# A selective scan's states: B applied by a transposing product with a diagonal operand, C broadcast and multiplied in place, states summed in PSUM

## The chip, the cores and the metric

The kernel runs on one core of a Trainium2 chip. The metric is the device time of one execution in microseconds; the profile covers one execution, in which the core's span and the granted clock of TensorE are also recorded.

## What is computed

The layer has three parts: an S4 kernel for 8 sequences of 256 channels by 256 taps, a Mamba block over the 257 rows of each sequence (the first is the class token), and a mixture of experts over all rows. The change touches the Mamba block. Cut to what matters, per sequence, with 512 inner channels `d` and 16 states `n`:

```python
xc = silu(conv(x_inner) + conv_b)          # four taps
x_dbl = xc @ x_proj_w.T                    # one dt column, 16 of B, 16 of C
dt = softplus(x_dbl[..., :1] @ dt_proj_w.T + dt_proj_b)
dA  = exp(einsum('bld,dn->bldn', dt, A))
dBx = einsum('bld,bln,bld->bldn', dt, Bs, xc)
def step(h, inp):                          # over the 256 positions t
    dA_t, dBx_t, C_t = inp
    h = dA_t * h + dBx_t
    return (h, einsum('bdn,bn->bd', h, C_t))
y = (ys + D * xc) * silu(z)
o = y @ out_proj_w.T + residual            # then a layer norm, gamma, beta
```

## The kernel before

The program has three stages, one behind the other: `states` (S4, to 105.7 us of the span), `mamba`, and the mixture of experts. All data are float32. In `mamba` a group is one sequence (8 groups, `g`), and each group has 16 steps, `n`. Channels are four blocks `k` of 128 partitions; time is two blocks `c` of 128.

A step of before is one state of all 512 channels. `bx_of` (L716, GpSimd, POOL) multiplies `dtxt` (dt times xc, time on the partitions) by B, a scalar of each partition there. `to_channels` (L1183, TensorE, PE) turns it back to channels with eight 128x128 transposes. `da_of` (L828, ScalarE, ACT) makes the four decays. `scan_of` (L981, VectorE, DVE) runs four scans of 256 positions into `hs`. `to_time` (L1196) turns `hs` to time again with eight transposes, so that C is a scalar of a partition; then `add_of` (L994, DVE) adds the product with C to `yt`, for time block 0 in 15 steps and for block 1 in 4, and `cy_of` with `yp_of` (ACT and POOL) does block 1 in the steps of `APART`. At a group's end `yt` is transposed to channels (L1317), gated (`yg`), multiplied by `wout` (L1325, "out") and normed (`o`, `h1`, `xt`).

Each engine runs its own queue in program order. `steps` (L590) writes it: in step n first the engine's `scan` part, then `finish` of the group before (output side), then `project` of the group after (input side: `xn`, `xin`, convolution, `xd`, `dtv`, `dt`, `dtx`, `dtxt`). The hand-written table `TURNS` says in which step each piece stands on each engine. Engines meet by semaphores: `scanned` is raised twice a step by the scans, `bt_ready` twice by TensorE. Groups overlap: while group g is scanned, g-1 is finished and g+1 is projected, so the steady piece is one period of 16 steps, run six times between the first group (no `finish`) and the last (no `project`).

In the profile a float32 transpose of 128x128 has one matmul record, and a float32 product has two: `out` is 8 matmuls in the code (2 time blocks by 4 channel blocks) and 16 records in the trace; one unit of `inproj` is 4 matmuls and 8 records.

## Time and profile before

| | before |
|---|---|
| median of 3 runs | 1051.1 us (1049.33 to 1053.96) |
| the profiled execution | 1054.05 us, its span 1052.2 us |
| mean granted TensorE clock | 0.903 |
| busy share: VectorE, TensorE, GpSimd, ScalarE | 81%, 74%, 65%, 49% |
| the stretch of the 512 scans | 151.9 to 727.2 us |

Busy time is the union of an engine's instructions; a matmul record's duration holds its latency, so that the cost of one in a row of many is read from the time of the whole row divided by its count. The granted clock is in parts of 2.4 GHz: 1.00 is the upper level and 0.50 the lower (1.2 GHz). Names on the left of an arrow are written, those on its right read.

### The profile page before, as it was taken

What the parts mean: (1) busy time and instruction counts of PE and PEld (TensorE: products, weight loads), DVE (VectorE), ACT (ScalarE), POOL (GpSimd) and SP (SyncE); (2) the same over time, 40 slices, a digit from 0 to 9 for tenths busy, and PEclk for the clock granted to TensorE, in tenths of its full rate; (3) what the DMA queues carried; (4) which work ended last, traced back from release to release, by engine and by line L of the source; (5) the groups of instructions that cost most, each with busy time, mean ns of one, the idle gap of its engine ahead of it and who ended that gap; (6) DMA issues with size and microseconds to landing.
All of it is one profiled execution on the core that took longest, in us unless ns stands there. A gap on an engine that the chain in (4) does not pass through costs nothing. (4 is left out here: it accounts for less than half of the span.)

```text
span 1052.2 us, 18953 instructions
## 1 busy us (share of the span) xinstructions
PE 777.7 (74%) x5998; PEld 701.2 (67%) x5998; DVE 850.4 (81%) x1468; ACT 511.1 (49%) x1145; POOL 678.9 (65%) x729
## 2 busy tenths in 40 slices
PE   0545547777787786687696778666249999999998
PEld 0545336666676675576585667565139999999998
DVE  7996249999999999999999999998685565565652
ACT  2101267755765666656566566743005443354431
POOL 4863135775876965967858768773246677787773
PEclk9999969898897898997897997988659999999999
DMA  4011101000001001001001000000213423433311
GB/s 140 1 42 42 41 1 31 1 1 24 29 1 40 14 2 51 1 1 51 2 10 40 0 10 30 2 20 1 100 30 126 125 87 122 143 87 131 109 56 29
DMA packets 36563, 46.68 MB, mean 44 GB/s; under 512 B 14118, under 2 KB 27324, under 8 KB 36226
## 3 DMA queue, kind: packets, MB, share of 16 engines
q1 hardware_dynamic: 28994, 32.94, 9.7%
q0 software_dynamic: 6912, 12.66, 4.0%
q8 instruction: 36, 0.59, 0.2%
q14 instruction: 45, 0.37, 0.1%
q10 hardware_dynamic: 576, 0.13, 0.1%
HBM read 33.57 MB, written 11.81 MB: 43 GB/s over the span
## 5 line engine op out<-in xcount | busy, mean ns | idle before, releaser
L988 DVE TENSOR_TENSOR_SCAN hs<-da,h,bank 128x256 f32<-128x256 f32 x512 | 338.9, 720 | 9.8 <-PE bank L1192 6.8
L1210 PE MATMUL bank<-ident,hs 128*128 128x128 f32 x1024 | 165.2, 310 | 111.8 <-DVE yt L1003 108.6
L1210 PEld LDWEIGHTS bank<-ident,hs 128*128 128x128 f32 x1024 | 132.6, 159 | 141.5 <-DVE hs L988 117.4
L835 ACT ACTIVATE da<-dt,neg_a 128x256 f32<-128x256 f32 x512 | 216.7, 503 | 8.6 <-issue 8.5
L724 POOL TENSOR_SCALAR bx<-dtxt,bc 128x512 f32<-128x512 f32 x256 | 185.8, 742 | 10.6 <-ACT dtxt L943 8.6
L1192 PE MATMUL bank<-ident,bx 128*128 128x128 f32 x1024 | 158.3, 307 | 3.9 <-POOL bx L724 3.9
L1192 PEld LDWEIGHTS bank<-ident,bx 128*128 128x128 f32 x1024 | 139.9, 162 | 6.5 <-issue 3.8
L1789 PE MATMUL bank<-w2s,hts 128*112 128x256 f32 x1152 | 139.3, 281 | 0.0
L1789 PEld LDWEIGHTS bank<-w2s,hts 128*112 128x112 f32 x1152 | 135.4, 175 | 0.1
L1774 PE MATMUL bank<-xes,w1s 128*128 128x306 f32 (+1 forms) x768 | 117.0, 314 | 5.2 <-DVE xes L1615 5.2
L1774 PEld LDWEIGHTS bank<-xes,w1s 128*128 128x128 f32 x768 | 115.6, 192 | 5.5 <-issue 5.5
L732 POOL TENSOR_TENSOR yp<-yp,cy 128x512 f32<-128x512 f32 x80 | 103.2, 1290 | 19.8 <-ACT cy L854 19.8
L1003 DVE SCALAR_TENSOR_TENSOR yt<-bank,bc,yt 128x512 f32<-128x512 f32 x152 | 107.6, 724 | 3.7 <-PE bank L1210 3.6
L854 ACT ACTIVATE cy<-bank,bc 128x512 f32<-128x512 f32 x80 | 54.8, 685 | 103.0 <-PE bank L1210 103.0
L1636 DVE TENSOR_TENSOR hts<-ht,hts 128x336 fp32r<-128x336 f32 (+1 forms) x128 | 75.5, 620 | 29.8 <-ACT ht L1487 29.1
L1486 ACT ACTIVATE hts<-bank 128x336 fp32r<-128x336 f32 (+1 forms) x128 | 56.4, 441 | 65.2 <-PE bank L1774 58.5
L1713 POOL DMA_INDIRECT out<-eo,idx x48 | 50.6, 1055 | 52.9 <-DVE eo L1647 46.4
L1647 DVE SCALAR_TENSOR_TENSOR eo<-bank,wslot,acc 112x256 f32<-112x256 f32 x48 | 23.0, 482 | 70.7 <-PE bank L1789 54.2
L1700 POOL DMA_INDIRECT xr<-xt_scr,idx x48 | 52.4, 1091 | 29.0 <-issue 27.2
L1030 DVE SCALAR_TENSOR_TENSOR cv<-xin,par,cv 128x256 f32<-128x256 f32 x96 | 60.5, 670 | 12.6 <-POOL cv L758 11.5
L1244 PE MATMUL bank<-xnt,win 128*128 128x256 f32 x256 | 66.8, 407 | 3.1 <-ACT xin L886 1.8
L1707 POOL DMA_INDIRECT acc<-out,idx x48 | 58.5, 1219 | 13.5 <-issue 13.5
(257 smaller groups left out, 1154.9 us busy)
## 6 DMA issues: line engine op xcount, KB each, us to landing
w<-in_c_fc SPq DMA_DIRECT2D x8, 1024.0 KB, 5.4
w<-in_c_proj SPq DMA_DIRECT2D x8, 1024.0 KB
k_scr<-k_sb SPq DMA_DIRECT2D x8, 256.0 KB, 2.5
x_res<-xn SPq DMA_DIRECT2D x8, 256.0 KB, 2.3
k_res<-k_in SPq DMA_DIRECT2D x8, 256.0 KB, 2.3
out<-h SPq DMA_DIRECT2D x8, 256.0 KB, 2.5
xt_scr<-xt SPq DMA_DIRECT2D x8, 256.0 KB, 2.3
k_in<-k_scr SPq DMA_DIRECT2D x60, 32.0 KB, 2.2
```

Of the source, the lines that this page charges most:

```text
L724: g_.tensor_scalar(bx[:, n % 4, c, :], dtxt[:, s, c, :], bc[:, s, c, n + 1:n + 2], 1.0, ALU.mult, ALU.mult).then_inc(bx_ready, 1)
L732: g_.tensor_tensor(yp[:, s, :], yp[:, s, :], cy[:, i % 2, :], ALU.add).then_inc(yp_added, 1)
L835: ins = a(da[:, n % 4, k, :], dt[:, s, k, :], ACT.Exp, scale=neg_a[:, k, n:n + 1])
L988: ins = v.tensor_tensor_scan(hs[:, n % 2, k, :], da[:, n % 4, k, :], bank[2 * (n % 2) + k // 2][:, (k % 2) * GT:(k % 2 + 1) * GT], h0[:, k ...
L1003: v.scalar_tensor_tensor(yt[:, s, c, :], bank[4 + c][:, :], scale, yt[:, s, c, :], ALU.mult, ALU.add)\
L1030: ins = v.scalar_tensor_tensor(cv[:, k, :], xin[:, k, 1 + tap:1 + tap + GT], conv_w[:, k, tap:tap + 1], cv[:, k, :], ALU.mult, ALU.add)
L1192: last = nc.tensor.transpose(b[:, i * GT + c * P:i * GT + (c + 1) * P], bx[:, n % 4, c, k * P:(k + 1) * P], ident[:, :])
L1210: last = nc.tensor.transpose(bank[4 + c][:, k * P:(k + 1) * P], hs[:, n % 2, k, c * P:(c + 1) * P], ident[:, :])
L1244: last = mm(P_BANK[:, i * GT:(i + 1) * GT], win[:, j, cols], xnt[:, j, :], start=(j == 0), stop=(j == KL - 1))
L1636: v.tensor_tensor(hts[:, 1, f, HALVES[h]], ht[:, i % 4, 0:n], hts[:, 0, f, HALVES[h]], ALU.subtract)\
L1774: last = mm(bank[2 + i % 4][:, 0:n], w1s[:, w, j, f * P:(f + 1) * P], xes[:, x, j, HALVES[h]], start=(step == 0), stop=(step == len(produc ...
L1789: product = mm(bank[6 + m % 2][0:SLOT_P, 0:L], hts[:, x, f, m * SLOT_P:(m + 1) * SLOT_P], w2s[:, w, f, :], start=(step == 0), stop=(step = ...
```

## The change

A step of after is a pair of states p = n // 2 for half of the channels (blocks 2kk and 2kk+1, kk = n % 2): still four scans a step and 64 a group.

- B: `db_of` (ACT) scales the 128x128 identity by B, one diagonal tile for each state and time block (two small activations a step). `spread` (PE) multiplies the `dtxt` block by these diagonals, four float32 matmuls of 256 columns a step, which transposes and applies B at once. `bx_of` is gone.
- C: `spread_c` (DMA queue of SP) writes the 16 rows of C to DRAM and reads them back broadcast to all partitions, in quarters of four states, into `cb`. `scale_of` (POOL) multiplies `hs` in place, one 128x1024 operation a step, which waits for the scans of that step.
- The sum over states: `sum_of` (PE) multiplies the identity by `hs`, two float32 matmuls of 512 columns a step, into `Y_BANK`, three steps later (`LAG`). `to_time`, `add_of`, `cy_of`, `yp_of`, the merge and the transposes of `yt` are gone; the gate reads `Y_BANK`.
- `hs` has four buffers instead of two. In `TURNS` `out` moves from step 4 to 6 on PE, the gate from 3 to 5 on POOL, `h1` from 6 to 9 (its first two operations, now `ln`, to 8), `o` from 5 to 6, `xt` from 8 to 11 and `dt` from 10 to 11 on DVE. In the first group `dtxt` of the first channel half no longer waits for the second.

```diff
-            bx = sa("bx", [P, 4, CH, DI])
...
-            hs = sa("hs", [P, 2, KD, GT])
...
+            db = sa("db", [P, 4, CH, 2 * P])
+            cb = sa("cb", [P, NS, GT])
+            da = sa("da", [P, 4, 2, 2, GT])
+            hs = sa("hs", [P, 4, 2, 2, GT])
...
+            Y_BANK, P_BANK, T_BANK = (bank[4], bank[5]), bank[6], bank[7]
...
-                pool=dict(rstdp=1, tap0=(3, 4), one_u=9, rel=9, dtx=11, merge=1, gate=3, rstd2=6, h1=6, rstd3=7),
+                pe=dict(xnt=1, inproj=(2, 3, 4, 5), xd=5, dtv=(6, 7), bc=9, dtxt=(13, 14), out=6, xtt=12, logit=13))
+            LAG = 3
...
+                def spread_c(g, s, quarter):
+                    if quarter == 0:
+                        sp.wait_ge(pu_took, NPU * g + pu_index("xd", g) + 1)
+                        sp.dma_start(c_scr[s], xdt[1 + NS:XD, :]).then_inc(c_written, 16)
+                        sp.wait_ge(c_written, 16 * (g + 1))
+                    states = slice(4 * quarter, 4 * quarter + 4)
+                    wait(sp, scaled, NS * (g - 1) + 4 * quarter + 4)
+                    apart(sp)
+                    sp.dma_start(cb[:, states, :], c_scr[s:s + 1, states, :].broadcast_to([P, 4, GT])).then_inc(cb_in[quarter], 16)
...
+                def scale_of(g, s, n):
                     it = g * NS + n
...
+                    if n % 4 == 0:
+                        pool.wait_ge(cb_in[n // 4], 16 * (g + 1))
+                        apart(pool)
+                    pool.wait_ge(scanned, 2 * (it + 1))
+                    p = n // 2
+                    c_of = cb[:, 2 * p:2 * p + 2, :].unsqueeze(2).broadcast_to([P, 2, 2, GT])
+                    g_.tensor_tensor(hs[:, n % 4, :, :, :], hs[:, n % 4, :, :, :], c_of, ALU.mult).then_inc(scaled, 1)
                 def scan(g, s, n, first, last):
...
+                    if n >= 1:
+                        scale_of(g, s, n - 1)
                     elif not first:
...
+                        scale_of(g - 1, 1 - s, NS - 1)
...
                     if n == turn["gate"] and not at_end(g):
...
+                        pool.wait_ge(gate_in, 2 * g + 2)
                         g_.tensor_tensor(yg[:, :, :], yg[:, :, :], zs[:, s, :, :], ALU.mult).then_inc(gated, 1)
-                    if n == turn["h1"] and not at_end(g):
+                    if n == turn["ln"] and not at_end(g):
                         pool.wait_ge(ln2_ready, g + 1)
...
                         chained(g_.tensor_tensor(o[:, :, :], o[:, :, :], ln_bc[:, 0:1, :].broadcast_to([P, CH, L]), ALU.mult), 2 * g + 1)
                         chained(g_.tensor_tensor(o[:, :, :], o[:, :, :], ln_bc[:, 1:2, :].broadcast_to([P, CH, L]), ALU.add), 2 * g + 2)
+                    if n == turn["h1"] and not at_end(g):
+                        pool.wait_ge(copied_k, 16 * (g + 1))
                         g_.tensor_tensor(h1[:, :, :], o[:, :, :], k_res[:, s, :, :], ALU.add).then_inc(h1_ready, 1)
...
                 def da_of(g, s, n):
                     it = g * NS + n
+                    p, kk = n // 2, n % 2
+                    if at_front(g) and n == 0:
+                        act.wait_ge(dve_front, 3)
+                    elif n < 2:
                         act.wait_ge(dt_ready, g + 1)
...
+                    for i in range(2):
+                        k = 2 * kk + i
+                        wait(act, scanned, 2 * (it - 4) + i + 1)
+                        for m in range(2):
+                            ins = a(da[:, n % 4, m, i, :], dt[:, s, k, :], ACT.Exp, scale=neg_a[:, k, 2 * p + m:2 * p + m + 1])
+                        ins.then_inc(da_ready, 1)
+                def db_of(g, s, j):
+                    p, c = j // 2, j % 2
+                    if j == 0:
+                        act.wait_ge(pu_took, NPU * g + pu_index("bc", g) + 1)
+                        apart(act)
+                    wait(act, bt_ready, 2 * (g * NS + 2 * (p - 4) + 2))
+                    for m in range(2):
+                        ins = a(db[:, p % 4, c, m * P:(m + 1) * P], ident[:, :], ACT.Copy, scale=bc[:, s, c, 1 + 2 * p + m:2 + 2 * p + m])
+                    ins.then_inc(db_ready, 1)
                 def scan(g, s, n, first, last):
                     if n < NS - 1:
                         da_of(g, s, n + 1)
                     elif not last:
                         da_of(g + 1, 1 - s, 0)
+                    if n < NS - 4:
+                        db_of(g, s, n + 4)
+                    elif not last:
+                        db_of(g + 1, 1 - s, n + 4 - NS)
...
                 def scan_of(g, s, n):
                     it = g * NS + n
-                    wait(dve, ht_ready, 2 * (it - 1))
...
+                    p, kk = n // 2, n % 2
+                    wait(dve, summed, it - 3)
+                    for i in range(2):
+                        k = 2 * kk + i
+                        dve.wait_ge(bt_ready, 2 * it + i + 1)
+                        dve.wait_ge(da_ready, 2 * it + i + 1)
+                        for m in range(2):
+                            ins = v.tensor_tensor_scan(hs[:, n % 4, m, i, :], da[:, n % 4, m, i, :],
+                                                       bank[2 * (n % 2) + i][:, m * GT:(m + 1) * GT],
+                                                       h0[:, k, 2 * p + m:2 * p + m + 1], ALU.mult, ALU.add)
+                        ins.then_inc(scanned, 1)
...
+                def spread(g, s, n):
+                    p, kk = n // 2, n % 2
                     it = g * NS + n
+                    if kk == 0:
+                        pe.wait_ge(db_ready, 2 * (NS // 2 * g + p + 1))
+                    if n < 2:
+                        pe.wait_ge(pu_took, NPU * g + pu_index(f"dtxt{kk}", g) + 1)
+                    for i in range(2):
+                        k = 2 * kk + i
+                        wait(pe, scanned, 2 * (it - 2) + i + 1)
+                        b = bank[2 * (n % 2) + i].rearrange("p (m t) -> p m t", m=2)
+                        for c in range(CH):
+                            last = mm(b[:, :, c * P:(c + 1) * P], dtxt[:, s, c, k * P:(k + 1) * P], db[:, p % 4, c, :], start=True, stop=True)
                         last.then_inc(bt_ready, 1)
...
+                def sum_of(g, s, n):
+                    p, kk = n // 2, n % 2
+                    if p == 0:
+                        wait(pe, gate_in, 2 * (g - 1) + kk + 1)
+                    pe.wait_ge(scaled, g * NS + n + 1)
+                    for m in range(2):
+                        last = mm(Y_BANK[kk][:, :], ident[:, :], hs[:, n % 4, m, :, :].rearrange("p i t -> p (i t)"),
+                                  start=(p == 0 and m == 0), stop=(p == NS // 2 - 1 and m == 1))
+                    last.then_inc(summed, 1)
                 def scan(g, s, n, first, last):
...
+                    if n < NS - 1:
+                        spread(g, s, n + 1)
+                    elif not last:
+                        spread(g + 1, 1 - s, 0)
+                    if n >= LAG:
+                        sum_of(g, s, n - LAG)
                     elif not first:
...
+                        sum_of(g - 1, 1 - s, n - LAG + NS)
...
                     if n == turn["out"] and not at_end(g):
...
                         pe.wait_ge(gated, g + 1)
...
```

Three places show the queues. Names: `bank` is PSUM, `wxp` and `xc` the operands of `xd`, `xnt` and `win` those of `inproj`, `wout` and `yg` those of `out`; lines of after are those of the changed file (L1165 is `spread`, L1175 `sum_of`, L1266 `out`, L735 `scale_of`).

TensorE, before, from the end of step 3 through the transposes of step 4 up to `out`, to the unit z0:

```order
L1210 MATMUL bank<-ident,hs 128x128 x8
L1185 ISA
L46 REGISTER_ALU
L1192 MATMUL bank<-ident,bx 128x128 x4
L46 REGISTER_ALU
L1192 MATMUL bank<-ident,bx 128x128 x4
L1321 REGISTER_ALU
L1325 MATMUL bank<-wout,yg 128x256 x8
L46 REGISTER_ALU
L1244 MATMUL bank<-xnt,win 128x256 x4
```

TensorE, after, from the end of step 5 (`xd`) through step 6 with `out` and the first `dtv` unit:

```order
L1216 MATMUL bank<-xc,wxp 33x256 x4
L46 ISA
L1165 MATMUL bank<-db,dtxt 128x2x128 x2
L46 REGISTER_ALU
L1165 MATMUL bank<-db,dtxt 128x2x128 x2
L1175 MATMUL bank<-hs,ident 128x512 x2
L1266 MATMUL bank<-wout,yg 128x256 x8
L46 REGISTER_ALU
L1224 MATMUL bank<-xdt,dtw 128x256 x2
```

The sixteen transposes of a step have become four matmuls of 2x128 columns and two of 512, and `out` now stands behind `xd`.

GpSimd, after, steps 3 to 6 (L757 is the first tap of the convolution, L788 the gate):

```order
L757 TENSOR_SCALAR cv<-xin,par 128x256 x2
L732 ISA
L735 TENSOR_TENSOR hs<-hs,cb 128x1024
L787 ISA
L788 TENSOR_TENSOR yg<-yg,zs 128x1024
L732 ISA
L735 TENSOR_TENSOR hs<-hs,cb 128x1024
```

Before, the gate stood ahead of the first taps; now it stands behind the scaling in step 5, and each scaling waits for the scans of the step before it in the program.

GpSimd before, in step 9 (`one_u` and `relv`) and behind it:

```order
L770 TENSOR_SCALAR ww<-uu 128x1024
L774 TENSOR_TENSOR relv<-relv,absv 128x1024
L46 ISA
L724 TENSOR_SCALAR bx<-dtxt,bc 128x512 x2
```

And after, from the norm of step 8 (L794, L795) to `relv` in step 10:

```order
L794 TENSOR_TENSOR o<-o,ln_bc 128x512
L795 TENSOR_TENSOR o<-o,ln_bc 128x512
L732 ISA
L735 TENSOR_TENSOR hs<-hs,cb 128x1024
L798 TENSOR_TENSOR h<-o,k_res 128x512
L769 TENSOR_SCALAR ww<-uu 128x1024
L732 ISA
L735 TENSOR_TENSOR hs<-hs,cb 128x1024
L773 TENSOR_TENSOR relv<-relv,absv 128x1024
```

`ww`, on which VectorE's `fix` (`absv`, L1059 of before) waits, has two norm operations, `h1` and a scaling ahead of it, and a scaling between it and `relv`.

## Rows read from the trace of the kernel before

**Rows 1.** Page, part 1: engine, busy us (share of span) xinstructions

```profile
PE 777.7 (74%) x5998; PEld 701.2 (67%) x5998; DVE 850.4 (81%) x1468; ACT 511.1 (49%) x1145; POOL 678.9 (65%) x729
```

**Rows 2.** Windows: stretch, its us, busy time of each engine, granted clock, DMA

```profile
core 0: us, PE busy (x) PEld busy (x) DVE busy (x) ACT busy (x) POOL busy (x), PEclk, DMA share, GB/s
151.90:727.20 575.30, 430.55 (x2722) 371.35 (x2720) 554.18 (x921) 368.41 (x787) 410.71 (x459) 0.88 0.05 17
300.20:375.50 75.30, 58.66 (x354) 51.15 (x354) 71.07 (x120) 47.71 (x102) 53.47 (x60) 0.84 0.06 19
326.90:331.00 4.10, 0.00 (x0) 0.00 (x1) 4.07 (x8) 0.41 (x2) 3.10 (x3) 0.76 0.01 2
331.00:342.50 11.50, 10.86 (x45) 9.64 (x46) 10.71 (x20) 6.86 (x16) 9.42 (x12) 0.50 0.27 83
830.00:1052.00 222.00, 217.57 (x1708) 216.63 (x1706) 127.39 (x199) 88.99 (x236) 156.30 (x143) 1.00 0.32 99
```

**Rows 3.** Groups by line, 230 to 720 us: busy, mean ns, idle before

```profile
L988 DVE TENSOR_TENSOR_SCAN hs<-da,h,bank 128x256 f32<-128x256 f32 x428 | 283.3, 720 | 2.4 <-issue 1.3 <-PE bank L1210 1.1
L1003 DVE SCALAR_TENSOR_TENSOR yt<-bank,bc,yt 128x512 f32<-128x512 f32 x126 | 89.2, 724 | 2.8 <-PE bank L1210 2.8
L724 POOL TENSOR_SCALAR bx<-dtxt,bc 128x512 f32<-128x512 f32 x212 | 153.9, 741 | 1.8
L732 POOL TENSOR_TENSOR yp<-yp,cy 128x512 f32<-128x512 f32 x68 | 87.7, 1290 | 3.3 <-ACT cy L854 3.3
L854 ACT ACTIVATE cy<-bank,bc 128x512 f32<-128x512 f32 x68 | 46.6, 685 | 90.4 <-PE bank L1210 90.4
L930 ACT ACTIVATE bc<-bank 128x66 f32<-128x66 f32 x6 | 1.4, 238 | 0.0
```

**Rows 4.** Line L790, once a group at the same place: first and last start

```profile
L790 POOL TENSOR_TENSOR yt<-yt,yp x7: 1273/1277/1282, 221.3 to 670.2; 128x512 f32<-128x512 f32 x7
```

**Rows 5.** Timeline of TensorE: start, us, line, count

```profile
311.09 1.04 PE L1192 MATMUL bank<-ident,bx 128*128 128x128 f32 x8
311.96 3.62 PE L1325 MATMUL bank<-wout,yg 128*128 128x256 f32 x16
315.42 1.89 PE L1244 MATMUL bank<-xnt,win 128*128 128x256 f32 x8
317.15 1.04 PE L1210 MATMUL bank<-ident,hs 128*128 128x128 f32 x8
325.76 1.13 PE L1258 MATMUL bank<-xdt,dtw 1*128 1x256 f32 x4 [0.25 <-ACT xdt L910]
```

**Rows 6.** Timeline of VectorE and GpSimd around the convolution

```profile
308.96 4.47 DVE L1030 SCALAR_TENSOR_TENSOR cv<-xin,par,cv 128x256 f32<-128x256 f32 x6 [0.49 <-POOL cv L758]
310.39 1.44 POOL L732 TENSOR_TENSOR yp<-yp,cy 128x512 f32<-128x512 f32 x1
315.53 1.27 POOL L732 TENSOR_TENSOR yp<-yp,cy 128x512 f32<-128x512 f32 x1
```

**Rows 7.** Single lines: duration in ns, least, median, most

```profile
L1030 DVE SCALAR_TENSOR_TENSOR cv<-xin,par,cv x96: 470/486/1385, 120.6 to 619.3; 128x256 f32<-128x256 f32 x96
L978 DVE TENSOR_SCALAR xt<-h,mv,rstd x16: 406/776/889, 264.4 to 747.4; 128x256 f32<-128x256 f32 x16
L724 POOL TENSOR_SCALAR bx<-dtxt,bc x256: 681/693/1832, 149.3 to 716.3; 128x512 f32<-128x512 f32 x128
L793 POOL TENSOR_TENSOR yg<-yg,zs x7: 2352/2357/2373, 230.7 to 677.5; 128x1024 f32<-128x1024 f32 x7
```

**Rows 8.** Timeline at the scans' beginning and end

```profile
141.53 0.69 DVE L1050 TENSOR_TENSOR dtx<-dt,xc 128x512 f32<-128x512 f32 x1
151.87 2.66 DVE L988 TENSOR_TENSOR_SCAN hs<-da,h,bank 128x256 f32<-128x256 f32 x4 [6.79 <-PE bank L1192]
724.53 2.64 DVE L988 TENSOR_TENSOR_SCAN hs<-da,h,bank 128x256 f32<-128x256 f32 x4
734.17 5.91 PE L1297 MATMUL bank<-wout,yg 128*128 128x256 f32 x16 [2.02 <-DVE yg L1082]
```

More of the change, by code:

```diff
@@ L682, in _ @@
                 keep_k(0, 0)
+                for quarter in range(4):
+                    spread_c(0, 0, quarter)
                 load(1)
@@ L780, in finish @@
                 def finish(g, s, n):
-                    if n == turn["merge"] and at_end(g):
+                    if n == 1 and at_end(g):
                         pool.wait_ge(copied_k, 16 * (g + 1))
@@ L809, in flush @@
                 def flush(g, s, front):
[L810 to L815 removed]
+                    if not front:
+                        scale_of(g, s, NS - 1)
                 steps(pool, scan, project, finish, flush)
@@ L1348, in flush @@
                     if front:
-                        to_channels(0, 0, 0)
+                        spread(0, 0, 0)
                     else:
-                        to_time(g, s, NS - 1)
+                        for n in range(NS - LAG, NS):
+                            sum_of(g, s, n)
                 steps(pe, scan, project, finish, flush)
```

247 lines of the change are left out of this document (51 added, 196 removed).

## The prediction

> **What bounds the kernel now.** I read the page's busy shares first: VectorE leads with 81%, ahead of TensorE's 74% [rows 1]. Shares mix three stages, so the windows come next: the scans take 575.3 us of the span, and there VectorE is busy 554.2 us; in one steady group of 75.3 us it is busy 71.1, TensorE 58.7, GpSimd 53.5, ScalarE 47.7 [rows 2]. A line that stands once a group at the same place gives the period: from 221.3 to 670.2 us in six steps, 74.8 us [rows 4]. So the first and the last group together take 575.3 - 6 x 74.8 = 126.4 us. The reader is to see that VectorE runs almost without a pause, and that TensorE is a near second: a change that relieves the one and loads the other has to be costed on both.
>
> **What VectorE loses.** The additions `yt` took 89.2 us for 126 [rows 3], 0.71 each; 19 a group are 13.5 us. The scans stay, 64 a group at 283.3/428 = 0.66, so 2.65 a step. VectorE's work falls from about 71.9 to 58.4 a group. If nothing else were to bind, that is the gain.
>
> **What ScalarE and GpSimd get.** ScalarE loses 11 readings of PSUM and two of step 0, 13 x 0.69 = 9 us a group [rows 3]. It gains 32 copies of 128x128: a 128x66 copy took 0.24, a 128x512 one with a scale 0.69 [rows 3], so 0.24 to 0.69, nearest the small one; I take 0.3, 10 us. It stays near 49 of 75 and off the path. GpSimd loses 32 `bx` at 0.73 and ten `yp` at 1.29 [rows 3] and the merge at 1.28 [rows 4], 37.5 us, and gains 16 operations of 128x1024 at 2.36, the price of the gate, which has two inputs in SBUF as well [rows 7]: 37.8 us. Its load is level, but not its place: `bx` waited for nothing from the scans, `scale_of` starts the moment the scans of its step end. The broadcast of C (2 MB a group through SP's queue) is needed 13 steps or more after its input, and GpSimd needs the first quarter only after the first scans; I cost it at nothing. If that cover were gone, a 512 KB transfer would stand in the scaling's way; LAG = 3 steps cover some 8 us of it.
>
> **What TensorE gets: the term that decides.** In a row of eight transposes the next line starts 0.87 us later, 0.109 each, at clock 1.00 [rows 5]. `out` is 8 float32 products of 256 columns and 16 records, and takes 311.96 to 315.42, 3.46 us: 0.216 a record, 0.43 a product [rows 5]. Nothing in the trace has 512 columns. From 128 to 256 columns a record grows by 0.107, so 512 would be 0.216 + 2 x 0.107 = 0.43 a record and 0.86 a product; the lower bound takes each product as one record at the transposes' 0.109 per 128 columns, 0.44. I take the upper one, since every float32 product in this trace has two records, those with few columns too.
> - Before, 16 transposes a step: 1.74 us at full clock.
> - After, `spread` 4 x 0.43 = 1.73 and `sum_of` 2 x 0.86 = 1.72: 3.45 us a step, 55.2 a group, against 2.65 of scans.
> - The rest stays: four `inproj` units 315.42 to 317.15, 1.73 each, 6.9; `out` 3.46; `xd` 1.73; two `dtv` at about 1 [rows 5]; 26 small products and transposes at 0.109, 2.8. Together 16.9.
>
> TensorE then has 72.1 us of work a group at full clock, nearly today's period, before it has waited for anything.
>
> **What TensorE waits for.** I walked one steady group, t = 0 where TensorE starts step 0, each engine in its program order, with the durations above. Two facts set it. First, `spread` for step n+1 needs the scans of n-1, whose bank it overwrites. Second, a VectorE operation with both inputs in SBUF, or a norm, waits while a GpSimd operation runs: a convolution operation takes 0.47 alone and up to 1.385, and in the 4.47 us of six of them GpSimd's own 1.27 became 1.44; `xt` has a median of 0.776 against 0.406; a `bx` of 0.69 took 1.83 behind the 1.2 us of `dt` [rows 6, 7]. The scans (2.65 beside any of it) and the gate's input, which read PSUM, are spared. The Trainium skill says the same as a lock (SBUF — State Buffer, "Who interferes with whom"): the second to issue fully blocks until the first is done, and scans with one SBUF input don't take part. By the longest wait that the trace shows, 0.9, each meeting would cost 0.9; by that rule 2.2, the data part of a 2.36 us operation. I take 2.2, since the 1.83 above shows a wait as long as the operation ahead (1.83 - 0.69 = 1.14 behind 1.2 us). The walk:
> - Step 4: the second convolution is ready at 22.7, together with the scaling of step 4, and the gate stands behind that; two blocks, it ends at 29.2 instead of 25.4. `silu` 0.65 and z1's reading 0.6 follow, `xd` starts at 30.5. TensorE was through at 28.2: **2.35 us idle**.
> - Step 6: `out` ends at 39.2, so VectorE, ready for `o` at 34.5, idles 4.8. TensorE doesn't.
> - Step 7: `ln2` meets the scaling, step 8 of VectorE starts at 46.3. GpSimd then has `ln` (2.6), a scaling, `h1` (1.3) and `ww` (1.1): `ww` ends at 53.8, and the next scaling starts ahead of `fix`, which ends at 57.2. The scans of step 10 start there. TensorE, through with step 10 at 55.2, needs them for `spread` of step 12: **3.85 idle**.
> - Step 11: `xt` meets a scaling (2.2), then `dt`; the scans of step 12 start at 67.4, TensorE had been done at 66.8 and needs their first half: **2.8 idle** with a rest of step 12.
>
> Sum: 72.1 + 2.35 + 3.85 + 2.8 + 0.3 for latencies = 81.4 us a period, against 74.8.
>
> **The sum.** Six periods: 6 x 6.6 = +40. First and last group: TensorE has 62.3 + 4.5 of waits, 67, in the first, and about 58 to the last scan in the last, 125 against 126.4: -1. Front: `dtx` of the first half is there at 142.2 (141.53 + 0.69), then transposes 1.1, reading 0.6, da beside it, and the first `spread` after the second half's transposes: the first scan at about 147.9 instead of 151.87 [rows 8], -4. End: before, from the last scans (to 727.2) to the end of `out` (740.1) 12.9 us [rows 8]; after, a scaling 2.4, one sum 1.7, the gate 1.6 and the second half of `out` 3, 8.7: -4. The stage behind is untouched. Profiled execution 1054 + 40 - 1 - 4 - 4 = 1085; it stands 3 us above the median of the runs, and small pieces at half clock after the new idle gaps should cost about as much, so **1085 us**, 3.2% slower.
>
> **The rivals.**
> - *GpSimd's longer operations don't hold VectorE*, or meet it rarely. For it: an order of arrival that I can't see in the trace. Against: the meetings are triggered by the same scan's end. All waits but 0.8, 1.3 and 1.1 go, the period is 75.3; +3 for six, -7 for first and last, -8 at the ends: 1054 - 12 = 1042, less 3: about 1040, faster by 1%. It decides where the waits fall from 9.3 to below about 4 us a group. 0.12.
> - *TensorE at half clock.* In 326.9 to 331.0 it did nothing, and from 331.0 to 342.5 it was busy 10.86 us at a granted clock of 0.50; the whole stretch has 0.88 [rows 2]. For it: three idle gaps a group. Against: it will be busy nearly 90% of the time, and in the last stage, busy 217.6 of 222 us, it had 1.00 [rows 2]. If one gap a group is followed by such a stretch, half of its 10.9 us of work is lost, 5.4 a group, about 1117; if the mean stays 0.88, 72.1/0.88 = 82 plus waits, 91 a period, about 1140. 0.10.
> - *A product with the identity costs what a transpose costs* (0.109 per 128 columns). TensorE has 27.9 + 16.9 = 45 a group, and VectorE sets the pace again: 58.4 + 2 for `out` and eight meetings at 0.9 to 2.2, 67.6 to 78, so 985 to 1065. Against: two records for every product. The change breaks even at 0.19 per 128 columns. 0.05.
> - *The change does less than it says*: C comes late, and each group waits for a quarter. The first use is 16 steps behind `xd`. 0.02, over 1100.
>
> **How the numbers follow.** My own case (0.70) gives 1065 to 1105: meetings at 0.9 instead of 2.2 make the period 78 and the time near 1062, a few late pieces more make it 1105. The range 1040 to 1118 takes in most of the first rival and the mild half-clock case, and leaves out some 2 in 10. A difference of 0.5%, 5 us, is about what a measurement of this kernel can tell. Faster (below 1046) has most of the first rival and some of the third, 0.11; same 0.06; slower 0.83.
>
> **What would show it.** The period of a line that stands once a group, 81 us; TensorE busy over 70 of it and at a clock near 1.00; `spread` rows 0.43 a product and `sum_of` 0.86; VectorE busy about 58 plus its blocked time, and idle before the scans, released by TensorE; convolution, `ln2`, `xt` and `fix` rows stretched by up to 2.2; the first scan near 148. The prediction is wrong if `sum_of` costs half, if VectorE's rows aren't stretched, or if the period stays at 75 with TensorE still waiting.

## The result, and the profile after

The changed kernel takes **1116.9 us** (median of 4 runs, 1113.1 to 1118.7) against 1050.2 (1047.8 to 1054.0) of the kernel before: a ratio of 1.063, interval [1.058, 1.067]. It is slower by 67 us where 34 were forecast; the range held it, at its upper edge. The profiled execution has a span of 1111.3 us against 1052.2, 59.1 more, and the account below is made against that.

Part 1 of the page after answers to [rows 1], the windows to [rows 2]: the stretch of the scans, one steady group, a piece of it that will matter, and 3.4 us of that piece (columns as there).

```profile
PE 932.2 (84%) x5422; PEld 717.7 (65%) x5422; DVE 826.1 (74%) x1315; ACT 524.8 (47%) x1297; POOL 690.0 (62%) x514
```

```profile
145.30:793.45 648.15, 590.69 (x2153) 392.89 (x2153) 533.73 (x771) 381.30 (x935) 423.26 (x246) 0.97 0.12 37
393.00:478.50 85.50, 76.58 (x284) 50.67 (x283) 71.55 (x104) 50.28 (x124) 55.62 (x34) 0.98 0.12 40
432.70:462.40 29.70, 26.00 (x87) 16.21 (x86) 26.70 (x38) 16.93 (x43) 22.05 (x15) 0.94 0.32 104
...
452.60:456.00 3.40, 3.40 (x9) 2.50 (x9) 3.24 (x9) 2.66 (x8) 3.18 (x2) 0.53 0.20 45
```

TensorE and VectorE have changed places at the top. In the stretch of the scans neither is as full as VectorE was: TensorE is busy 91% of it and VectorE 82%, where VectorE had 96% before. The gate is the line that stands once a group, as in [rows 4]:

```profile
L788 POOL TENSOR_TENSOR yg<-yg,zs x6: 2519/2523/2526, 246.2 to 673.8; 128x1024 f32<-128x1024 f32 x6
```

That is 427.6 us in five steps, a period of **85.5 us** where it was 74.8 and 81.4 were forecast. The new lines, from the groups of 230 to 720 us (busy, mean ns of one, idle before and its releaser), against [rows 3]:

```profile
L983 DVE TENSOR_TENSOR_SCAN hs<-da,h,bank 128x256 f32<-128x256 f32 x361 | 237.9, 724 | 30.3 <-PE bank L1175 26.4 <-ACT da L831 3.7
L1165 PE MATMUL bank<-db,dtxt 128*128 128x256 f32 x726 | 188.1, 402 | 22.7 <-DVE hs L983 21.4
L842 ACT ACTIVATE db<-ident,bc 128x128 f32<-128x128 f32 x181 | 61.7, 390 | 0.0
```

The scans are as quick as before (724 ns against 720). In these 490 us they wait for TensorE 26, and TensorE waits for them 21. Two engines that each wait for the other are a sign that no single one sets the pace all the way round. The timeline of TensorE over one group shows where. These are all its rows from 399.86 to 484.53 that begin with idle time (in brackets, with what ended it), and some of the rows behind them:

```profile
399.86 0.44 PE L1199 MATMUL bank<-ident,xn 128*128 128x128 f32 x2 [1.91 <-DVE xn L971]
400.13 1.89 PE L1165 MATMUL bank<-db,dtxt 128*128 128x256 f32 x8
401.86 1.88 PE L1175 MATMUL bank<-hs,ident 128*128 128x512 f32 x4
403.58 1.89 PE L1210 MATMUL bank<-xnt,win 128*128 128x256 f32 x8
...
420.94 1.99 PE L1210 MATMUL bank<-xnt,win 128*128 128x256 f32 x8 [1.69 <-ACT zs L894]
423.70 1.91 PE L1216 MATMUL bank<-xc,wxp 128*33 128x256 f32 x8 [0.76 <-ACT zs L894]
...
452.39 3.38 PE L1165 MATMUL bank<-db,dtxt 128*128 128x256 f32 x8 [2.96 <-DVE hs L983]
455.56 2.23 PE L1175 MATMUL bank<-hs,ident 128*128 128x512 f32 x4
...
462.44 2.41 PE L1165 MATMUL bank<-db,dtxt 128*128 128x256 f32 x8 [0.78 <-DVE hs L983]
...
484.53 0.44 PE L1199 MATMUL bank<-ident,xn 128*128 128x128 f32 x2 [1.91 <-DVE xn L971]
```

From one row's start to the next, `spread` takes 401.86 - 400.13 = 1.73 us and `sum_of` 403.58 - 401.86 = 1.72: both as forecast. The group ends with the idle time in the last row, so it holds 1.69 + 0.76 + 2.96 + 0.78 + 1.91 = 8.1 us of it (7.7 to 8.8 in the five groups). Behind the longest one the next two rows take 1.8 us more than their like: the granted clock of 452.60 to 456.00 was 0.53, which is the lower level but for its edges, after 2.96 us in which TensorE did nothing. The whole group is 484.53 - 399.86 = 84.7.

Four rows of VectorE in the same group, from `o` to `xt` (its waits in brackets), and two of GpSimd beside it:

```profile
432.74 0.69 DVE L1122 TENSOR_TENSOR o<-bank,x_res 128x512 f32<-128x512 f32 x1 [5.82 <-PE bank L1266]
...
437.20 2.75 DVE L971 TENSOR_SCALAR o<-o,mv,rstd 128x256 f32<-128x256 f32 x2
...
447.66 3.37 DVE L1037 SCALAR_TENSOR_TENSOR absv<-ww,uu 128x1024 f32<-128x1024 f32 x1 [2.60 <-POOL ww L769]
...
457.23 2.74 DVE L971 TENSOR_SCALAR xt<-h,mv,rstd 128x256 f32<-128x256 f32 x2
```

```profile
446.58 1.04 POOL L769 TENSOR_SCALAR ww<-uu 128x1024 f32<-128x1024 f32 x1
447.59 2.36 POOL L735 TENSOR_TENSOR hs<-hs,cb 128x1024 f32<-128x1024 f32 x1
```

`ww` ends at 447.6, the scaling starts at once, `fix` starts beside it and takes 3.37 us. This is the chain that the walk has in its step 7, with `ww` ahead of a scaling and `fix` meeting it. The two norms `o` and `xt`, a pair of operations each, take 2.75 where they meet a scaling.

### The profile page after: what moved, and what is told of

It reads as the page before. It is cut to its first block and busy times, and to the rows that moved or that the text cites. A ratio compares the mean times of both kernels' runs of the same rounds, so it can differ in the third digit from the quotient of the medians.

```text
span 1111.3 us, 16993 instructions
## 1 busy us (share of the span) xinstructions
PE 932.2 (84%) x5422; PEld 717.7 (65%) x5422; DVE 826.1 (74%) x1315; ACT 524.8 (47%) x1297; POOL 690.0 (62%) x514
## 3 DMA queue, kind: packets, MB, share of 16 engines
q1 hardware_dynamic: 33858, 49.85, 14.1%
## 5 line engine op out<-in xcount | busy, mean ns | idle before, releaser
L735 POOL TENSOR_TENSOR hs<-hs,cb 128x1024 f32<-128x1024 f32 x128 | 305.7, 2390 | 146.4 <-DVE hs L983 144.5
L1165 PE MATMUL bank<-db,dtxt 128*128 128x256 f32 x1024 | 263.3, 401 | 24.4 <-DVE hs L983 22.6
L1165 PEld LDWEIGHTS bank<-db,dtxt 128*128 128x128 f32 x1024 | 196.7, 198 | 87.1 <-DVE hs L983 39.2
L1175 PE MATMUL bank<-hs,ident 128*128 128x512 f32 x512 | 243.8, 600 | 0.0
L831 ACT ACTIVATE da<-dt,neg_a 128x256 f32<-128x256 f32 x512 | 217.6, 498 | 13.8 <-DVE hs L983 12.5
L1175 PEld LDWEIGHTS bank<-hs,ident 128*128 128x128 f32 x512 | 99.8, 195 | 72.8 <-issue 64.6
L1008 DVE SCALAR_TENSOR_TENSOR cv<-xin,par,cv 128x256 f32<-128x256 f32 x96 | 84.6, 921 | 12.3 <-POOL cv L757 10.9
L842 ACT ACTIVATE db<-ident,bc 128x128 f32<-128x128 f32 x256 | 87.0, 389 | 0.0
L1210 PE MATMUL bank<-xnt,win 128*128 128x256 f32 x256 | 63.6, 393 | 12.9 <-ACT zs L894 10.1
L1210 PEld LDWEIGHTS bank<-xnt,win 128*128 128x128 f32 x256 | 49.3, 196 | 35.4 <-ACT zs L894 15.1
L1416 ACT ACTIVATE xes<-bank 128x336 fp32r<-128x336 f32 x32 | 12.7, 450 | 100.2 <-PE bank L1699 100.2
```

What stands on the lines that cost most here:

```text
L735: g_.tensor_tensor(hs[:, n % 4, :, :, :], hs[:, n % 4, :, :, :], c_of, ALU.mult).then_inc(scaled, 1)
L831: ins = a(da[:, n % 4, m, i, :], dt[:, s, k, :], ACT.Exp, scale=neg_a[:, k, 2 * p + m:2 * p + m + 1])
L842: ins = a(db[:, p % 4, c, m * P:(m + 1) * P], ident[:, :], ACT.Copy, scale=bc[:, s, c, 1 + 2 * p + m:2 + 2 * p + m])
L1008: ins = v.scalar_tensor_tensor(cv[:, k, :], xin[:, k, 1 + tap:1 + tap + GT], conv_w[:, k, tap:tap + 1], cv[:, k, :], ALU.mult, ALU.add)
L1165: last = mm(b[:, :, c * P:(c + 1) * P], dtxt[:, s, c, k * P:(k + 1) * P], db[:, p % 4, c, :], start=True, stop=True)
L1175: last = mm(Y_BANK[kk][:, :], ident[:, :], hs[:, n % 4, m, :, :].rearrange("p i t -> p (i t)"), start=(p == 0 and m == 0), stop=(p == NS / ...
```

## The experiments

All ratios are to the kernel before, whose median was 1049 to 1054 us in the sets of runs; "after" is the changed kernel. The period is read from the gate's starts, the sixth less the first, over five.

**1. Is it the scaling?** The product with C is left out; everything else stays.

```diff
-                    g_.tensor_tensor(hs[:, n % 4, :, :, :], hs[:, n % 4, :, :, :], c_of, ALU.mult).then_inc(scaled, 1)
+                    pool.sem_inc(scaled, 1)
```

> The changed kernel with the product with C left out (the outputs lack C); GpSimd only passes the semaphore on. Theory 1, TensorE's queue sets the period (72 us of work) and the waits on top of it, some 12 us, come from VectorE's operations that a long GpSimd operation holds: the period falls from 85.5 to 75 or 76 and the time to about 1045; VectorE's norms return to 0.41 us each and the convolution to 0.48. Rival 2, VectorE with its blocked time sets the pace and TensorE has slack: 58 us of work and a few waits, a period near 66, about 990. Rival 3, TensorE's clock or rate alone: nothing changes, about 1110.

Measured: **1042.3 us**, ratio 0.992 [0.990, 0.995]. Window of 255 to 620 us, and two of VectorE's groups in it (busy, mean ns):

```profile
255.00:620.00 365.00, 359.45 (x1382) 244.25 (x1381) 289.03 (x500) 242.73 (x597) 83.62 (x84) 1.00 0.15 47
```

```profile
L1037 DVE SCALAR_TENSOR_TENSOR absv<-ww,uu 128x1024 f32<-128x1024 f32 x5 | 6.0, 1200 | 0.0
L971 DVE TENSOR_SCALAR o<-o,mv,rstd 128x256 f32<-128x256 f32 x10 | 3.5, 396 | 0.0
```

TensorE is busy 359 of 365 us at clock 1.00, so that it sets the pace, and the first and sixth gate start at 234.96 and 607.64, a period of 74.5. So TensorE's work in this design, with 1.1 us of idle time in it, is 74.5 us a group, just the period of before, and the 11 us above it come with the scaling. The same two groups in the kernel after:

```profile
L1037 DVE SCALAR_TENSOR_TENSOR absv<-ww,uu 128x1024 f32<-128x1024 f32 x5 | 16.9, 3373 | 13.0 <-POOL ww L769 13.0
L971 DVE TENSOR_SCALAR o<-o,mv,rstd 128x256 f32<-128x256 f32 x10 | 13.7, 1418 | 0.0
```

`fix` is 2.17 us longer, a pair of norms 2.0: a meeting with a 2.36 us scaling costs VectorE 2.0 to 2.2 us. This is what the Trainium skill says (SBUF — State Buffer, "Who interferes with whom"): the later of the two waits until the earlier is through; the trace agrees, with waits of 2.0 to 2.2 beside an operation of 2.36.

**2. Shorter scalings.** The same work in two operations of 128x512.

```diff
+                    for m in range(2):
+                        ins = g_.tensor_tensor(hs[:, n % 4, m, :, :], hs[:, n % 4, m, :, :], c_of[:, m, :, :], ALU.mult)
+                    ins.then_inc(scaled, 1)
```

> The changed kernel with each scaling of 128x1024 written as two operations of 128x512 (1.27 us each, the same computation). Theory 1: a held VectorE operation waits for at most 1.1 instead of 2.2 us, norms of two operations gain half, the convolution with six operations gains little since it meets both halves: the period falls by 3 to 5, about 1085 to 1100. A rival by which a wait is for GpSimd's whole work and not for the operation that runs: no gain, 1115 or more, since GpSimd's work grows by 2.9 us a group.

Measured: **1104.6 us**, 1.052 [1.049, 1.055], 12 us better than after, less of a gain than expected, although GpSimd's work grew (it is busy 258 of 365 us against 236).

```profile
L1039 DVE SCALAR_TENSOR_TENSOR absv<-ww,uu 128x1024 f32<-128x1024 f32 x5 | 11.4, 2287 | 13.8 <-POOL ww L771 13.8
L973 DVE TENSOR_SCALAR o<-o,mv,rstd 128x256 f32<-128x256 f32 x10 | 8.3, 872 | 0.0
```

`fix` fell from 3.37 to 2.29 and the pair of norms from 2.84 to 1.74: the wait shrinks with the length of GpSimd's operation. But the wait for `ww` stayed (13.8 us in five), and the gain is small.

**3. Half of TensorE's new sum.** One of the two products of `sum_of` is left out.

```diff
-                    for m in range(2):
+                    for m in range(1):
...
```

> The changed kernel with one of the two 512-column products of a step left out (half of the states are not summed). TensorE's work falls by 16 x 0.86 = 13.8 us a group, to 58. Theory 1: the period falls, but only to what VectorE with its held operations and GpSimd's order allow, about 79 to 80, so about 1075 to 1080: 6 of the 13.8. Rival 2 (VectorE sets the pace already): unchanged, 1112 to 1117. If TensorE alone counted, without the chain behind it: 71.7 a period, about 1030.

Measured: **1111.8 us**, 1.058 [1.055, 1.061], as the rival had it (1112 to 1117). My theory's figure missed by over 30 us: TensorE has 0.86 x 16 = 13.8 us less work a group, the kernel takes 5 us less in all, and the period is 86.8. In its timeline two gaps have grown (1.69 to 3.76, 2.96 to 4.79), and the rows behind them take about twice what such rows take at full clock:

```profile
419.46 3.78 PE L1210 MATMUL bank<-xnt,win 128*128 128x256 f32 x8 [3.76 <-ACT zs L894]
424.00 3.62 PE L1216 MATMUL bank<-xc,wxp 128*33 128x256 f32 x8 [0.76 <-ACT zs L894]
...
454.26 3.78 PE L1165 MATMUL bank<-db,dtxt 128*128 128x256 f32 x8 [4.79 <-DVE hs L983]
```

```profile
434.62 0.69 DVE L1122 TENSOR_TENSOR o<-bank,x_res 128x512 f32<-128x512 f32 x1 [9.19 <-PE bank L1266]
```

The clock is part of this result. In after, `z1` and `xd` behind their gaps ran at full speed (1.99 and 1.91), and VectorE waited 5.82 us for `out`; here they take 3.78 and 3.62, and VectorE waits 8.8 to 9.2 in every group. The mean clock of 255 to 620 us is 0.88 where it was 0.98. So two things kept the gain from coming: the stretch from `o` to `xt` takes VectorE 24.5 us as before, and in the other stretches the lower clock took back what the shorter sum gave. How much this kernel would gain at full clock no run shows.

**4. The sum in float32r.** This is a reduced float32, whose product is one record instead of two; the sum loses low bits by it. `scale_of` writes to a tile `hr` of type float32r, and the identity of `sum_of` has that type too. The scans then wait for the scaling of `hs`, and no longer for its sum.

```diff
-                        last = mm(Y_BANK[kk][:, :], ident[:, :], hs[:, n % 4, m, :, :].rearrange("p i t -> p (i t)"),
+                        last = mm(Y_BANK[kk][:, :], identr[:, :], hr[:, n % 4, m, :, :].rearrange("p i t -> p (i t)"),
```

> The changed kernel with the sum over states in reduced float32: the scaled states go to a tile of that type and the identity is one too, so a product should have one record instead of two (the sum loses low bits). TensorE's work falls by up to 20 us a group. Theory 1: the floor of VectorE's chain is met as in the half sum, about 1070 to 1080, although TensorE has 7 us less work than there. If TensorE alone counted: about 1000.

Measured: **1090.1 us**, 1.038 [1.036, 1.041], less of a gain than expected (1070 to 1080). `sum_of` is one record a product. From row start to row start it takes 401.84 - 401.19 = 0.65 us, and the spread ahead of it 1.54 instead of 1.73, together 2.19 instead of 3.45:

```profile
399.65 1.89 PE L1170 MATMUL bank<-db,dtxt 128*128 128x256 f32 x8
401.19 0.81 PE L1180 MATMUL bank<-hr,identr 128*128 128x512 f32 x2
401.84 1.89 PE L1215 MATMUL bank<-xnt,win 128*128 128x256 f32 x8
```

TensorE loses 16 x 1.26 = 20 us of work a group here, and the period only 1.7 (83.8). Here too the lower clock takes a share: the spread behind `xn` takes 3.18 us or more in all five groups (in two of five in after), and where `xd` ran at half speed as well, VectorE waited 8.5 to 8.7 us for `out` instead of 6.1 to 6.3. Of the 24 us between the two spans 8 lie ahead of the first gate (238.6 against 246.2), 8 in the five periods and 8 behind. Of what this kernel gained over number 3, how much is the shorter sum and how much the wait that the scans no longer have for it, is not told apart.

**5. Moving what is late, one at a time.** The gate on GpSimd from step 5 to 4, on which `zs` waits; `ww` from 9 to 8, on which `fix` waits; both.

```diff
-                pool=dict(rstdp=1, tap0=(3, 4), one_u=9, rel=10, dtx=12, gate=5, rstd2=7, ln=8, h1=9, rstd3=11),
+                pool=dict(rstdp=1, tap0=(3, 4), one_u=8, rel=10, dtx=12, gate=4, rstd2=7, ln=8, h1=9, rstd3=11),
```

> The changed kernel with the gate on GpSimd one step earlier (4 instead of 5). In the changed kernel ScalarE's first reading of the z units waits 4.9 us a group for the gate, because the gate still reads the buffer zs that it overwrites, and TensorE behind it idles 1.7. Theory 1 (this wait, which my walk had missed, is part of the 4 us a group by which the period exceeds the forecast): ScalarE's wait and TensorE's 1.7 us go, and what clock they cost with them; the gate now stands ahead of the scaling of step 3, so VectorE may meet it in the second convolution. 2 us a group of 7: 1117 - 8 to - 14, about 1105, range 1098 to 1112. Rival (the waits are a chain in which one only takes the place of another): unchanged within 3 us, 1114 to 1120.

> The changed kernel with ww (the first of GpSimd's two operations of step 9) in step 8, ahead of h1 and one scaling. In the changed kernel VectorE idles 2.6 us a group for ww before fix, fix itself is stretched from 1.2 to 3.4 us by the scaling that runs beside it, the scans behind it come late, TensorE idles 2.96 us before the spread of step 12 and then runs 3.4 us at half clock. Theory 1 (this wait is on the path, with the clock behind it): both go, 3.0 + 1.5 us a group, period 85.4 to 81: 1117 - 7 x 4.5 = about 1086, range 1080 to 1096. Rival (another wait takes its place): 1105 to 1117.

> Both moves at once: gate in step 4, ww in step 8. Theory 1 (the two waits are separate and add up): 1117 - 12 - 31 = about 1074, range 1066 to 1086. Rival (they are one chain): no more than the better one alone, 1086 to 1105. Work without waits would give TensorE 73.6 a group, so about 1035 is the floor of any such move.

Measured: **1115.9** (1.064 [1.060, 1.068]), **1126.1** (1.073 [1.069, 1.077]) and **1123.5** (1.071 [1.067, 1.075]). The rival held for the first. For the other two my theory fell altogether, and they are slower than their rivals had it, too. In the third the wait for `ww` is gone and `fix` takes 2.32; but now `xt` waits, for its `rstd`:

```profile
446.97 2.32 DVE L1037 SCALAR_TENSOR_TENSOR absv<-ww,uu 128x1024 f32<-128x1024 f32 x1
458.45 2.74 DVE L971 TENSOR_SCALAR xt<-h,mv,rstd 128x256 f32<-128x256 f32 x2 [2.89 <-POOL rstd L724]
```

And GpSimd's timeline of that kernel says why: from 445.86 on one operation follows the other, up to the `rstd` that `xt` waits for and the scaling behind it (to 460.7).

```profile
445.86 2.35 POOL L735 TENSOR_TENSOR hs<-hs,cb 128x1024 f32<-128x1024 f32 x1
448.17 2.25 POOL L798 TENSOR_TENSOR h<-o,k_res 128x512 f32<-128x512 f32 x1
...
455.02 2.34 POOL L735 TENSOR_TENSOR hs<-hs,cb 128x1024 f32<-128x1024 f32 x1
```

GpSimd, busy 62% of the span in after, is full here: 14.67 of the 14.84 us. In after it is busy 19.9 of the 23.8 us from `ln2` to the end of `dt`. Between `ln` and `xt` it has two norm operations, `ww`, `h1` and `relv` besides a scaling a step; whichever of them stands last is what VectorE waits for.

The wait of `xt` alone doesn't make the second and third slower. From `o` to `xt` they take VectorE 23.7 us, 0.7 less than after. But from `xt` to `xn` they take 2 us more on the mean. There TensorE's gap ahead of the spread, 0.4 to 0.8 us in after, has grown to 1.8 to 2.0, and the spread behind it runs at half speed; this is the second kernel:

```profile
465.88 3.78 PE L1165 MATMUL bank<-db,dtxt 128*128 128x256 f32 x8 [1.99 <-DVE hs L983]
```

VectorE's scans behind it wait 2.79 us for TensorE, where they waited 0.57 in after.

**6. Does the half clock cost anything?** TensorE gets 16 transposes of the identity, 1.75 us of work for nothing, into its gap ahead of the spread of step 12.

```diff
+                    if n == 11:
+                        wait(pe, tu_dve, NTD * g)
+                        for i in range(16):
+                            nc.tensor.transpose(T_BANK[:, (i % 4) * P:(i % 4 + 1) * P], ident[:, :], ident[:, :])
```

> The changed kernel with 16 transposes of the identity into the idle bank T_BANK ahead of the spread of step 12, where TensorE idles 2.96 us a group and then runs a spread of 3.38 us at half clock instead of 1.9. They are 1.75 us of work for nothing. Theory A (the half clock behind the gap is on the path, and a shorter gap avoids it): the gap becomes about 1.2, spread and sum of step 12 take 1.9 again, 1.8 us a group for 7 groups, 1117 - 13 = about 1104. Theory B (the clock behind a gap costs nothing, as the scans are late anyway): unchanged, 1114 to 1119. Theory C (work is work: the scans that TensorE waits for are themselves late by TensorE's earlier work): up to 1.75 a group more, about 1129.

Measured: **1121.8 us**, 1.068 [1.065, 1.071], 5 us slower than after by the medians, though the two intervals overlap. It lies between what theory B and theory C had. In a group that can be laid over the one above:

```profile
433.02 0.69 DVE L1122 TENSOR_TENSOR o<-bank,x_res 128x512 f32<-128x512 f32 x1 [5.83 <-PE bank L1270]
457.52 2.75 DVE L971 TENSOR_SCALAR xt<-h,mv,rstd 128x256 f32<-128x256 f32 x2
```

```profile
452.68 2.41 PE L1165 MATMUL bank<-db,dtxt 128*128 128x256 f32 x8 [1.23 <-DVE hs L983]
462.75 2.40 PE L1165 MATMUL bank<-db,dtxt 128*128 128x256 f32 x8 [1.81 <-DVE hs L983]
```

The gap shrank from 2.96 to 1.23, the spread behind it takes 2.41 instead of 3.38, and VectorE didn't notice: from `o` to `xt` it takes 457.52 - 433.02 = 24.50 us, and 457.23 - 432.74 = 24.49 in after. The time saved is found in front of the next spread as gap (1.81 instead of 0.78). Theory B holds for this stretch: it belongs to VectorE and GpSimd, and TensorE's clock in it costs nothing. The 5 us are lost in other groups: in three of them the spread behind the second gap, now 1.81, takes about 3.3 us, and VectorE comes to its next `xn` 1.7 us later than in after. That the clock counts there is seen in after as well. Its groups, from one transposing of `xn` to the next, take 86.4 and 86.8 us where the spread right behind `xn` took over 3 us, and 84.7, 85.2 and 84.7 where it took 1.9; VectorE's way from `xn` to the next `o` is 37.2 us there instead of 35.7.

**7. The whole table of turns, and float32r.** `o` to 7, `ln2` and `rstd2` to 8, `ln` to 9, `h1` to 10, `stats3` to 11, `rstd3` to 12, `xt` to 13, `xtt` and `logit` to 14 and 15, with `ww` in 8 and the gate in 4: GpSimd's operations are spread over more steps. Four kernels: the sum in float32r with halved scalings and the moves of number 5 only; this with the whole table; this with `db` and `dtxt` in float32r too; and the table alone, in float32.

```diff
-                dve=dict(stats1=0, xn=1, conv=(3, 4), fix=9, dt=11, yg=(2, 3), o=6, ln2=7, stats3=10, xt=11),
+                dve=dict(stats1=0, xn=1, conv=(3, 4), fix=9, dt=11, yg=(2, 3), o=7, ln2=8, stats3=11, xt=13),
...
+            db = sa("db", [P, 4, CH, 2 * P], F32R)
+            dtxt = sa("dtxt", [P, 2, CH, DI], F32R)
```

> The two moves and the sum over states in float32r (one record a product; the earlier run showed about 0.45 us less than half of today's 1.72 for two of them: 0.65 to 0.5), the scaling in two halves of 128x512. TensorE's work falls to about 53 us a group, so it is no bound. Theory 1 (VectorE's own 58.4 us and its waits set the pace then): 58.4 + about 5 x 2.2 of meetings + 5.8 for out is 75 to 77, so 1045 to 1065. Rival (the scheduling moves bring nothing once TensorE has room): as the float32r kernel without the moves, 1085 to 1092.

> The float32r sum over states with scaling in halves, ww in step 8 and the gate in step 4 as in the earlier run of 1082, and now VectorE's and GpSimd's late steps moved behind what they waited for: o from 6 to 7, ln2 and rstd2 to 8, ln to 9, h1 to 10, stats3 to 11, rstd3 to 12, xt to 13, xtt and logit to 14 and 15. In the run of 1082 VectorE idled 4.4 us a group before xt and 4.0 before o. Theory 1 (VectorE's waits set the period once TensorE has room): both go, period 80.5 to 73, so 1082 - 7 x 7.5 = about 1030, range 1022 to 1050. Rival (as in the moves of ww and gate, a wait goes and another takes its place): 1070 to 1082.

> The same with dtxt and db in float32r as well, so that spread is one record a product too: TensorE's work falls from about 52 to 34 us a group. Theory 1 (TensorE's waits and half clock still delay VectorE a little, by the spread that comes behind xn, xt and the convolution): 5 to 15 us less than the kernel with the sum alone. Rival (VectorE's own work with its meetings is the bound): the same within 3 us.

> The changed kernel in float32 throughout, scaling in one operation a step, with only the table of turns of the 1057 and 1034 us kernels: gate 4, one_u 8, o 7, ln2 and rstd2 8, ln 9, h1 10, stats3 11, rstd3 12, xt 13, xtt and logit 14 and 15. TensorE's work is the 74.5 us a group that the kernel without scaling showed. Theory 1 (the waits behind VectorE's late steps are what stands between 74.5 and 85.5; moved together they go, where moved one by one they only changed place): period 78 to 81, 1065 to 1090. Rival (the waits come from VectorE's meetings with the 2.4 us scalings and from the half clock behind them, whatever the order): 1100 to 1125.

| kernel | us | ratio to before | period |
|---|---|---|---|
| after | 1116.9 | 1.063 [1.058, 1.067] | 85.5 |
| float32r sum, halves, moves of number 5 | 1081.8 | 1.030 [1.026, 1.033] | 81.9 |
| the same with the whole table | 1057.2 | 1.004 [1.002, 1.007] | 78.4 |
| and `spread` in float32r | **1034.2** | 0.984 [0.981, 0.988] | 75.0 |
| the table alone, all in float32 | 1107.7 | 1.053 [1.050, 1.056] | 84.7 |

None of the first three came where it was expected. The first is 8 us faster than number 4 (1081.8, expected 1045 to 1065), and how much of that the halves gave and how much the moves, no run tells apart; the whole table missed its range by 7 us (1057.2, expected 1022 to 1050); float32r in `spread` gave 23 us where 5 to 15 were expected.

What the rest of the table is worth beyond the moves of number 5 is read by the ratios: 27 us in float32r (1.030 to 1.004) and 19 in float32 (1.071, the third kernel of number 5, to 1.053). Against after, the table in float32 gains 10. The rival held for it (1100 to 1125): TensorE's idle time is 6.7 us in the group shown by its timeline, where it was 8.1, but the spreads behind two of its gaps still run below full speed (the second gap, of 1.91 us, is ahead of the transposes of `xn` that stand before the spread):

```profile
454.14 2.91 PE L1165 MATMUL bank<-db,dtxt 128*128 128x256 f32 x8 [2.53 <-DVE hs L983]
...
479.23 3.07 PE L1165 MATMUL bank<-db,dtxt 128*128 128x256 f32 x8
```

With float32r in `spread` too TensorE is out of the way. There it is busy 223 of 365 us at a mean clock of 0.74, and VectorE is busy 331; what the clock costs there no run shows:

```profile
255.00:620.00 365.00, 223.26 (x891) 161.53 (x892) 331.22 (x487) 233.76 (x585) 293.44 (x240) 0.74 0.14 44
```

This version is faster than both kernels, by 1.6% than the one before and by 7% than the changed one. The gain over the one before isn't in the steady group, where the periods are 75.0 and 74.8. It is at the rims of the Mamba stage: the first scan starts 7 us earlier (144.5 against 151.9), the first and last group together take 115 us instead of 126, and `out` ends 4 us sooner behind the last scans. The kernel before was not run with float32r in its products, so this is no comparison of the two designs at one precision.

## Why the prediction came out as it did, point by point

- **Direction, and what TensorE's new products cost in float32: right.** 1.73 and 1.72 us a step, 3.45 together, as forecast; experiment 1 shows that their sum leaves nothing to gain, since TensorE's own work is a period of before. The Trainium skill has the reason for the size (FP8 and Floating Point Precision, "TensorE Precision Notes"): true float32 takes four passes. For 256 columns an estimate from that is 4 x 256 / 2.4 GHz = 0.43 us, and the trace agrees with 0.43. The price of a one-record product stood in the trace before, too: not all data are float32, the last stage multiplies float32r pieces, and there 96 products of 336 columns take 14.1 us, 0.147 each. The rival of a cheap product could have been costed from that.
- **A meeting with GpSimd costs 2.2: right.** 2.0 to 2.2 by experiment 1, and half of it with halved operations (2). The meetings stand where the walk put them at `ln2`, `fix` and `xt`, and it missed those of `xn` in every group.
- **TensorE's remaining work: 16.9 forecast, 19.3 measured** (74.5 - 55.2). This step was mis-sized by 2.4 us a group. About 1.1 of it is idle time that stays without the scaling (5.6 us of the 365), 0.77 of it ahead of `xd`; part of the rest is that a spread behind another unit takes 1.83 instead of 1.73. The whole isn't itemised.
- **TensorE's waits: 9.3 forecast, 8.1 of idle time in the group shown, in other places.** `xd` 2.35 became `z1` 1.69 and `xd` 0.76; 3.85 for step 12 became 2.96; 2.8 behind `xt` became 0.78; and 1.91 before the transposes of `xn` was not in the walk. The wait of `z1` has another cause than the one I gave: `zs` waits for the gate, which now stands two steps later. Taking that cause away gains nothing that can be measured (5).
- **The half clock: under-priced.** I left it out of the steady period and allowed some 3 us for it in all. It adds 1.8 us to TensorE's rows in the group shown. By experiment 6 that is free in the stretch from `o` to `xt`; behind `xn` it costs VectorE 1.6 us in two of the five groups. The rival of a half clock had its mild case at 5.4 us a group; it came, at less than half of that, beside the forecast's own waits.
- **First and last group: -1 forecast, +9 measured.** The stretch of the scans is 648.15; less six periods of 85.5 it leaves 135, where it was 126. This is the second mis-sized step. In the first group TensorE stood 4.44 us for `xn` and ran the next spread in 3.62:

```profile
154.27 1.09 PE L1199 MATMUL bank<-ident,xn 128*128 128x128 f32 x4 [4.44 <-DVE xn L971]
155.15 3.62 PE L1165 MATMUL bank<-db,dtxt 128*128 128x256 f32 x8
...
226.72 0.44 PE L1199 MATMUL bank<-ident,xn 128*128 128x128 f32 x2 [1.91 <-DVE xn L971]
```

  From the one to the other it is 72.5 us, where I had put 67 for the first group; about 62.6 are left for the last, where I had 58.
- **The ends: nearly right.** The first scan is at 145.30, 6.6 us earlier than in [rows 8] (forecast 4); from the last scans to the end of `out` it is 8.2 us against 12.9 (forecast 4 less). The stage behind came out 2.4 us shorter.
- **C's broadcast and ScalarE: right** in being nearly free: the scans waited 3.7 us in 490 for ScalarE's `da`. A copy of 128x128 took 0.39, between the bounds (0.3 taken).

The sum: 6 x 10.7 = +64, +9, -6.6, -4.7, -2.4 make 59; the forecast had 6 x 6.6 = +40, -1, -4, -4 = 31. Of the 28 between them 24 lie in the period (TensorE's work 14, its waits with the clock behind them 10) and 10 in the first and last group, less 6 at the ends and behind. That the range held the time, by 1.1 us, is luck: its upper part was drawn for late pieces and a mild half clock, not for the two mis-sized steps.

**What the account by one engine hides.** I had added waits to TensorE's work as if the group were TensorE's, and the number came near. The experiments show a group of two kinds of stretches. Here is VectorE's time from the start of `o` to that of `xt`, on to `xn`, and on to the next `o`, least and most of five groups:

| kernel | `o` to `xt` | `xt` to `xn` | `xn` to `o` |
|---|---|---|---|
| after | 24.5 | 24.5 to 25.1 | 35.7 to 37.2 |
| no scaling (1) | 19.5 | 23.1 to 23.7 | 31.7 |
| half of the sum (3) | 24.5 | 21.9 to 23.4 | 39.3 to 40.5 |
| the sum in float32r (4) | 24.6 | 20.4 to 22.6 | 37.1 to 38.6 |
| `ww` in step 8 (5) | 23.8 | 26.7 to 27.0 | 35.7 to 37.4 |
| filler (6) | 24.5 | 24.5 to 26.7 | 35.7 to 37.4 |

From `o` to `xt` nothing that was done to TensorE changed the time, and only what was done to GpSimd did: that stretch is GpSimd's queue and VectorE's meetings. In the other two TensorE's work counts, and its clock with it. With less work TensorE has longer gaps and then runs more rows at half speed, and so the shorter sums of 3 and 4 gained 2.2 and 3.5 us between `xt` and `xn`, by the means, and lost 3.5 and 1.3 between `xn` and `o`. Leaving out the scaling, which holds VectorE and opens the gaps, gave 75 us (1).

## What to carry to other kernels

When work moves from one engine to a less busy one, ask what that engine's queue holds at that place in the loop, not what share of the span it is busy: here GpSimd, at 62%, was busy 84% of the stretch from `ln2` to `dt`, and the operation that stood last there was waited for. A float32 product with an identity or a diagonal is no cheap way to transpose or to add: a step's products took 3.45 us in float32 and 0.95 in float32r, and a kernel built on such products has to bear the lower precision or count them first. Where two engines alternate as the bound, moving one late operation handed the wait on; moving the whole row of them gained more where the other engine had room. And where work is taken from an engine whose clock falls behind gaps, look at the rows behind the gaps before you conclude that its work didn't count.
